# Rearranging the start of an attention and feed-forward block: queues of x, order of the hidden table, the first layer norm and the weight scaling

## What was changed

x's third channel tile of the first half is loaded from ScalarE's DMA queue, ahead of `b1`. On SyncE's queue the small MLP weights and the first third of the q and k weights go ahead of the second half of x. On TensorE the second hidden matmuls `pre1` and all four `ta` steps go ahead of `var0.0`, the spread `rstd0.0` comes right behind it, and `tb0`, `tb1` go ahead of the second half's mean. On ScalarE all six GELU pieces stand ahead of the first square root, with the three squares between the fourth and the fifth; the second table load for GELU is no longer needed. ScalarE scales the weights of k = 1, GpSimd keeps k = 0 and 2, and the semaphore of these weights becomes three. On VectorE both table copies move up behind the first half's normalisation.

```diff
--- before.py
+++ after.py
@@ -88,8 +88,7 @@
 
 
 PE_ORDER = order("""
-    pre0 shift mean0.0 pre1 var0.0 ta0 ta1 mean0.1 rstd0.0 ta2 ta3 qka0.0 tb0 turn qka1.0 tb1 qka0.1 qkb0.0 qkb1.0
-    var0.1 qkb0.1 qkc0.0 rstd0.1 qkc1.0 qkc0.1 qk0.0 qk1.0 qk0.1 qkh1.1 m0.0 qk1.1 qkh0.2 qk0.2 v0 m0.1 m0.2 m0.3
+    pre0 shift pre1 mean0.0 ta0 ta1 ta2 ta3 var0.0 rstd0.0 tb0 tb1 mean0.1 qka0.0 turn qka1.0 qka0.1 qkb0.0 qkb1.0 var0.1 qkb0.1 qkc0.0 rstd0.1 qkc1.0 qkc0.1 qk0.0 qk1.0 qk0.1 qkh1.1 m0.0 qk1.1 qkh0.2 qk0.2 v0 m0.1 m0.2 m0.3
     m0.4 m0.5 qkh1.2 m0.6 qk1.2 m0.7 ct0 m1.0 m1.1 v1 m1.2 s0.0 s0.1 m1.3 m1.4 s0.2 pv0.0 m1.5 m1.6 v2 s0.3 m1.7
     pv0.2 s0.4 m2.0 pv0.1 ct1 m2.1 s0.5 s0.6 m2.2 pv0.3 s0.7 v3 m2.3 m2.4 pv0.5 s1.0 pv0.4 s1.1 m2.5 pv0.6 m2.6 s1.2
     s1.3 pv0.7 s1.4 m2.7 pv1.0 m3.0 s1.5 m3.1 pv1.2 ct2 pv1.1 s1.6 s1.7 m3.2 qkh0.3 m3.3 qk0.3 qkh1.3 qk1.3 m3.4
@@ -306,7 +305,7 @@
     ready = [sem(f"ready{i}") for i in range(len(tiles))]
     free = [sem(f"free{i}") for i in range(len(tiles))]
     names = ("iotas", "pads", "consts", "masks", "w1_in", "b1_in", "mlp2_in", "b2_in", "wqkv_v_in", "vec_in",
-             "coord", "unit_rows", "shift_made", "shift_ready", "hid_ready", "turned", "w1_high", "w1_ready", "tab_ready", "tab_made", "tab_out", "wh_ready", "whv_ready", "wl_ready",
+             "coord", "unit_rows", "shift_made", "shift_ready", "hid_ready", "turned", "w1_high", "w1_ready", "tab_ready", "tab_made", "tab_out", "whv_ready", "wl_ready",
              "cols_ready", "var_ready", "std_ready",
              "pool_added", "xc_ready", "sq_ready", "xs_ready", "sqs_ready", "rstd_ready", "folded", "xn_ready",
              "xh_ready", "xl_pool", "xl_dve", "qh_ready", "ones", "p_ready", "pv_done", "osb_ready", "sums_in",
@@ -319,6 +318,7 @@
     S = {n: sem("s_" + n) for n in names}
     x_in = [[sem(f"x_in{f}{k}") for k in range(KC)] for f in range(2)]
     wqkv_in = [sem(f"wqkv_in{k}") for k in range(KC)]
+    wh_ready = [sem(f"wh_ready{k}") for k in range(KC)]
     raw_in = [sem(f"raw_in{i}") for i in range(2)]
     bias_in, bias_top, bias_low = ([sem(f"bias_{n}{p}") for p in range(PAIRS)] for n in ("in", "top", "low"))
     swap_in = [sem(f"swap_in{p}") for p in range(PAIRS)]
@@ -454,15 +454,16 @@
 
         with nc.allow_non_contiguous_dma(reason="biases by partition"):
             sp.dma_start(w1r, mlp_w1.rearrange("(o k) n -> o k n", o=1)).then_inc(S["w1_in"], 16)
-            for f in range(2):
-                for k in range(KC):
-                    sp.dma_start(t[:, k, half(f)], x_v[:, k, half(f)]).then_inc(x_in[f][k], 16)
+            for k in range(KC - 1):
+                sp.dma_start(t[:, k, half(0)], x_v[:, k, half(0)]).then_inc(x_in[0][k], 16)
             wqkv = qkv_w.rearrange("(k p) n -> p k n", p=P)
-            sp.dma_start(wtmp[:, 0, 0:2 * C], wqkv[:, 0, 0:2 * C]).then_inc(wqkv_in[0], 16)
             sp.wait_ge(S["pads"], 2)
             sp.dma_start(w2p[:, 0, 0:HEADS], mlp_w2[0:P]).then_inc(S["mlp2_in"], 16)
             for hh in range(2):
                 sp.dma_start(w2p[seat(hh), 1, 0:HEADS], mlp_w2[P:MLP]).then_inc(S["mlp2_in"], 16)
+            sp.dma_start(wtmp[:, 0, 0:2 * C], wqkv[:, 0, 0:2 * C]).then_inc(wqkv_in[0], 16)
+            for k in range(KC):
+                sp.dma_start(t[:, k, half(1)], x_v[:, k, half(1)]).then_inc(x_in[1][k], 16)
             for k in range(1, KC):
                 sp.dma_start(wtmp[:, k, 0:2 * C], wqkv[:, k, 0:2 * C]).then_inc(wqkv_in[k], 16)
             sp.wait_ge(S["qkb_pads"], 1)
@@ -567,10 +568,10 @@
         clear(qkb_cs[:, :])
         for hh in range(2):
             shape(qkb_cs[:, PAIRS:], -D - SEAT * hh, [[0, PAIRS]], 1, CS)
-        for k in range(KC):
+        for k in (0, 2):
             src, high, _ = weight_views(k, 0)
             pool.wait_ge(wqkv_in[k], 16)
-            nc.gpsimd.tensor_scalar(high, src, WS, None, ALU.mult).then_inc(S["wh_ready"], 1)
+            nc.gpsimd.tensor_scalar(high, src, WS, None, ALU.mult).then_inc(wh_ready[k], 1)
         nc.gpsimd.memset(v[:, :, :, D:], 1.0).then_inc(S["ones"], 1)
         for f in range(2):
             remainder(pool, nc.gpsimd, 0, f, 0, "xl_pool")
@@ -740,7 +741,7 @@
                 if n // KC != part:
                     continue
                 if (s, p, part) == (0, 0, 0):
-                    pe.wait_ge(S["wh_ready"], k + 1)
+                    pe.wait_ge(wh_ready[k], 1)
                     pe.wait_ge(S["xh_ready"], k + 1)
                 elif (s, p, part) == (0, 0, 1):
                     pe.wait_ge(S["wl_ready"], k + 1)
@@ -1093,6 +1094,7 @@
         for s in free:
             act.sem_inc(s, 1)
 
+        act.dma_start(t[:, KC - 1, half(0)], x_v[:, KC - 1, half(0)]).then_inc(x_in[0][KC - 1], 16)
         act.dma_start(b1r, mlp_b1.rearrange("(o n) -> o n", o=1)).then_inc(S["b1_in"], 16)
 
         def table_of(function):
@@ -1122,14 +1124,17 @@
             hidden_out(q)
         for k in range(KC):
             square(0, 0, k)
+        for q in (4, 5):
+            hidden_out(q)
+        table_of(ACT.Sqrt)
         deviation(0, 0)
-        hidden_out(4)
+        act.wait_ge(wqkv_in[1], 16)
+        src, high, _ = weight_views(1, 0)
+        nc.scalar.activation(high, src, ACT.Copy, scale=WS).then_inc(wh_ready[1], 1)
         for k in range(KC):
             high_part(0, 0, k)
-        hidden_out(5)
         for k in range(KC):
             square(0, 1, k)
-        table_of(ACT.Sqrt)
         deviation(0, 1)
         for k in range(KC):
             high_part(0, 1, k)
@@ -1356,7 +1361,7 @@
         def weights_rest(s):
 
             k, a = PARTS[s]
-            dve.wait_ge(S["whv_ready"], s - KC + 1) if a else dve.wait_ge(S["wh_ready"], s + 1)
+            dve.wait_ge(S["whv_ready"], s - KC + 1) if a else dve.wait_ge(wh_ready[k], 1)
             src, high, low = weight_views(k, a)
             nc.vector.scalar_tensor_tensor(out=low, in0=src, scalar=WS, in1=high, op0=ALU.mult, op1=ALU.subtract)\
                 .then_inc(S["wl_ready"], 1)
@@ -1374,14 +1379,14 @@
         weights_rest(0)
         for k in range(KC):
             normalise(0, 0, k)
+        dve.wait_ge(S["b2_in"], 16 * RT)
+        table_out(0)
+        table_out(1)
         weights_rest(1)
         for k in range(KC):
             centred(0, 1, k)
         weights_rest(2)
-        dve.wait_ge(S["b2_in"], 16 * RT)
-        table_out(0)
         rest(0, 0, 1)
-        table_out(1)
         rest(0, 0, 2)
         dve.wait_ge(S["turned"], 1)
         columns = tiles[PLACE["mean", 0, 1][0]][:, HALF + 2 * HT2:HALF + 2 * HT2 + ROWS + 1]
```

## The program it belongs to

```python
def _relative_bias(h, w, mlp_w1, mlp_b1, mlp_w2, mlp_b2):
    coords = stack(meshgrid(arange(h), arange(w), indexing='ij'), -1).reshape(-1, 2)
    rel = (coords[:, None] - coords[None, :]) / denom          # denom = 31, 31
    hidden = gelu(rel @ mlp_w1 + mlp_b1, approximate=False)    # 192 hidden values
    return transpose(hidden @ mlp_w2 + mlp_b2, (2, 0, 1))      # one table per head, 8 heads

def _ln_c(v, eps=1e-6):                                        # over channels
    return (v - mean(v, axis=1)) / sqrt(var(v, axis=1) + eps)

tokens = _ln_c(x).reshape(b, c, n).transpose(0, 2, 1)
q, k, v = split(tokens @ qkv_w + qkv_b)                        # 8 heads of 48
attn = softmax(q * 48**-0.5 @ k.T + relative_bias)
x = x + (attn @ v) @ proj_w + proj_b
t = tokens_of(x)
t = t + bitlinear(gelu(bitlinear(_ln_t(t), W1, b1)), W2, b2)   # signs of weights, absmax-scaled output
```

## The kernel as it stood

| | us |
|---|---|
| time, median of 3 runs | 352.71 (352.61 to 353.95) |
| the profiled execution's own time | 353.3 |
| its span on the slowest core (core 5) | 351.6 |
| spans of the eight cores | 347.9 to 351.6 |
| TensorE busy | 311.9 (89%) |
| VectorE busy | 260.3 (74%) |
| ScalarE busy | 192.9 (55%) |
| GpSimd busy | 93.5 (27%) |

### Profiler output for the unedited kernel

One profiled execution on the slowest core, in us unless ns is written; L12 is line 12 of the kernel. 1 busy time (PEld: TensorE's weight loads), 2 busy tenths in 40 slices (PEclk: granted clock), 3 DMA queues, 4 the chain that ended last, 5 costly groups with the idle time before them and its releaser, 6 DMA issues.

```text
span 351.6 us, 4751 instructions; the slowest of 8 cores (347.9 to 351.6 us)
## 1 busy us (share of the span) xinstructions
PE 311.9 (89%) x1788; PEld 133.1 (38%) x1788; DVE 260.3 (74%) x402; ACT 192.9 (55%) x255; POOL 93.5 (27%) x91
## 2 busy tenths in 40 slices
PE   5898998866999999999797997987999999899950
PEld 4544443222332323233232333233484554544440
DVE  3537647667989599999996998663739785599956
ACT  5545441106246265659888766986453665697020
POOL 2440300002205004098902698246001010000001
PEclk9559999889999999999999999999989999999995
DMA  6800699990044596947905600000000000000005
GB/s 125 261 20 9 114 210 212 210 196 3 0 64 99 88 204 124 266 83 135 196 0 178 161 0 2 1 2 0 2 0 0 2 0 2 1 1 2 0 0 179
DMA packets 11929, 27.71 MB, mean 79 GB/s; under 512 B 3758, under 2 KB 6594, under 8 KB 11394
## 3 DMA queue, kind: packets, MB, share of 16 engines
q1 hardware_dynamic: 9616, 27.09, 35.1%
q10 hardware_dynamic: 2290, 0.31, 0.6%
HBM read 24.47 MB, written 1.70 MB: 74 GB/s over the span
## 4 chain that ended last, share of the span: by engine, by line
PE 62%; DVE 10%; POOL 10%; ACT 7%; issue 5%; DMA 4%; ACTq 1%; SPq 0%; DVEq 0%; POOLq 0%
PE acc L843 10%; PE ring L938 9%; PE ring L910 9%; PE ring L769 7%; PE ring L824 7%; POOL xn L595 7%; PE ring L890 5%; PE ring L789 3%; PE ring L807 2%; POOL zp L619 2%; DMA t<-x 2%; ACT zp L1023 2%; ACT xn L1060 2%; DMA qk<-ct 2%; DVE ring L1230 2%
## 5 line engine op out<-in xcount | busy, mean ns | idle before, releaser
L1230 DVE CUSTOM_DVE_ANT_1 ring<-ring,bias 128x1024 f32<-128x1024 f32 x64 | 77.7, 1236 | 9.7 <-PE ring L807 8.2
L1023 ACT ACTIVATE zp<-zp 128x1024 f32<-128x1024 f32 x64 | 64.8, 1048 | 16.3 <-DVE zp L1237 10.9
L843 PE MATMUL acc<-zp,v 128*64 128x512 f32 x256 | 67.9, 615 | 4.9 <-ACT zp L1023 4.7
L1237 DVE TENSOR_TENSOR zp<-ring,bias 128x1024 f32<-128x1024 f32 x48 | 57.8, 1220 | 10.4 <-PE ring L824 6.6
L619 POOL TENSOR_TENSOR zp<-zp,bias 128x1024 f32<-128x1024 f32 x16 | 37.8, 2364 | 104.0 <-ACT zp L1016 104.0
L824 PE MATMUL ring<-qk 64*128 64x512 f16 x384 | 49.3, 378 | 3.7 <-DMA qk<-ct 1.9
L824 PEld LDWEIGHTS ring<-qk 64*128 64x128 f16 x384 | 15.7, 94 | 42.7 <-issue 13.3
L910 PE MATMUL ring<-xn,room 128*128 128x512 f16 x144 | 31.7, 379 | 0.0
L1016 ACT ACTIVATE zp<-ring 128x1024 f32<-128x1024 f32 x16 | 16.3, 1020 | 26.7 <-PE ring L824 23.7
L769 PE MATMUL ring<-xn,room 128*128 128x512 f16 x117 | 28.2, 394 | 1.7 <-DVE cm L1230 0.6
L807 PE MATMUL ring<-qk 64*128 64x512 f16 x96 | 26.1, 386 | 2.3 <-DVE cm L1230 1.2
(11 more groups left out here) (170 smaller groups left out, 441.9 us busy)
## 6 DMA issues: line engine op xcount, KB each, us to landing
bias<-tab SPq DMA_DIRECT2D x8, 696.0 KB, 18.9
room<-L_ffn_W SPq DMA_DIRECT2D x2, 2304.0 KB, 11.8
bias<-tab SPq DMA_DIRECT2D x16, 256.0 KB, 14.6
bias<-tab SPq DMA_DIRECT2D x8, 448.0 KB, 8.0
bias<-tab SPq DMA_DIRECT2D x8, 248.0 KB, 6.4
t<-x SPq DMA_DIRECT2D x6, 256.0 KB, 7.0
out<-t SPq DMA_DIRECT2D x5, 256.0 KB, 2.9
room<-L_conv_qkv_w SPq DMA_DIRECT2D x3, 384.0 KB, 6.7
```

Of the source, the lines that this page charges most:

```text
L843: last = nc.tensor.matmul(acc[SEAT * hh:SEAT * (hh + 1), f, :], v[:, j, 2 * p + hh, :], zp[:, (u * NT + j) % Z, hh, :], start=first, stop= ...
L1023: nc.scalar.activation(probs(u, j), probs(u, j), ACT.Exp, scale=SCALE).then_inc(S["p_ready"], 1)
L1230: nc.vector.tensor_tensor_reduce(out=image(buf[:, :]), in0=image(buf[:, :]), in1=max_bias(u, hh, i), scale=1.0, scalar=-3.0e38, op0=ALU.ad ...
L1237: nc.vector.tensor_tensor(lines(probs(u, j)), image(buf[:, :], 2), score_bias(u, j), ALU.add)\
```

## Expected

The prediction took TensorE to bound the kernel, at half clock from 9 to 24 us on the slowest core. Its terms, -1.9 - 0.5 - 1.0 + 1.0, summed to -2.4 us, giving 350.3 us, within 347.8 to 353.2.

## On the chip

The edit saved 0.94% of the run time.

| | before | after |
|---|---|---|
| median of 20 runs, us | 354.31 | 350.44 |
| ratio after to before | | 0.9906 (95% interval 0.9879 to 0.9934) |
| spans of the eight cores, us | 347.9 to 351.6 | 342.2 to 351.0 |
| first v projection starts, mean of the cores, us | 54.65 | 51.81 |
| from there to the end of the span, mean | 295.0 | 294.3 |

The kernel became 0.94% faster, which is 3.3 us. Most of it, 2.84 us, is there when the first v projection starts, and the rest of the kernel keeps it.

A forecast was written before the change was run, and what follows sets the result against it.

The forecast's parts named there:

- pre1 ahead of the first mean, to fill TensorE's idle stretch: Before the first mean TensorE idles 3.88 us; the 1.92 us half hidden table runs there instead of behind it, about -1.9 us.
- what is moved there costs double: On the slowest core TensorE works at half clock from 9 to 24 us, so work moved into that stretch costs double.
- Four table groups ahead of the variance, and the closing of two idle stretches: Table matmuls replace waiting for the squares; waits of 0.76 and 0.83 us before the first projections mostly close, -1.0 us.
- off the path: ScalarE drops one table load and takes one scaling from GpSimd, claimed not to matter for the time; no size given.
- x's last third on a second queue: The channel sum, which waits 2.1 us for x, could end 1 us sooner; counted as -0.5 us.
- b1, the bias of the hidden table, queued behind 256 KB of x: If b1 lands 2 us later, the shifts, first GELU and channel sum slip; counted as +1.0 us.
- The gain is carried to the end whole: The summed early gain of 2.4 us was to reach the kernel's end undiminished.
- the bias table that comes back from HBM: Before the first row maximum, where 0.9 us was waited for it; written sooner now, so it was not to bind.
- The sum of -2.4 us: Total of the early-stage terms: -1.9 - 0.5 - 1.0 + 1.0 us.

## Looking back

### Why the prediction had the time right and a main step of it wrong

The time came out as forecast: 350.4 us measured, 350.3 predicted, and the gain of 0.94% lies beyond the half per cent. That the two numbers meet so closely is luck: the forecast took 2.4 us off 352.71, the median of three runs, while 20 runs of the kernel before gave 354.31 and the gain is 3.3 us. The reasons were only partly those that were given.

**The main cause is TensorE's clock, not gaps that were filled.** On average over the eight cores the first v projection starts 2.84 us earlier (54.65 to 51.81 us). Up to there TensorE's idle time is the same in both kernels (5.69 and 5.74 us), while the busy time lost at the half clock (1.2 GHz instead of 2.4) fell from 7.06 to 3.91 us. The first 24 variance matmuls show it in one row: 5.28 us on seven of eight cores before, 2.84 to 3.35 us on all cores after. That the clock alone can give such a gain is shown by a kernel in which nothing is moved: with 12 useless matmuls (2.94 us) put into the idle stretch before the first mean, and all else as before, the ratio to the kernel before was 0.989 (0.982 to 0.996), no worse than that of the whole change (0.991), and the lost time fell to 3.41 us, though the mean itself started 0.5 us later.

**What brings the clock down.** In the kernel before, TensorE idles 1.9 to 3.9 us ahead of the first mean on every core, and the granted clock falls between 7.4 and 10.7 us. After the change the second half of the hidden table (pre1) lies in that stretch, 1.28 us are left on average, and by the granted clock the first fall comes at 15.0 to 17.4 us on seven cores. The one that falls sooner, core 3 at 11.1 us, is the one with the longest rest (2.23 us). With the 12 matmuls none falls before 13.0 us. The length of the rest alone doesn't decide: behind 1.87 us two cores of the kernel before fell at 8.5 and 10.7 us, and behind 2.03 us a core of the changed kernel kept the clock until 15.0 us. The Trainium skill, TensorE: Matmul & The Clock Gate, section "HAM oscillation — how this bites in real kernels", describes this: waits between groups of matmuls bring the clock back to half, and the work behind them runs cold. The traces agree: behind the waits of 1.9 to 3.9 us the granted clock was 0.50 until 20.9 to 24.9 us on seven cores.

**The step that failed: pre1 ahead of the first mean, to fill TensorE's idle stretch, predicted -1.9 us.** With pre1 put back behind the mean in the changed kernel, the first v projection started 1.12 us later; with pre1 alone moved ahead of the mean in the kernel before, it started 1.53 us earlier. Each is one profiled execution, with an error of 0.5 to 0.6 us in the difference, and in the whole time neither shows: with it put back the kernel took 348.8 and 350.5 us, and moved alone it gave a ratio of 0.998 (0.994 to 1.002). So the step is smaller than predicted, and it does not work as was said. It didn't shorten the idle time in all, which grew by 0.41 us in the second case; it saved 2.07 us of half clock. The prediction had seen the clock ("what is moved there costs double") but took the stretch of half clock from 9 to 24 us as given. It didn't ask whether the moved work would bridge the very idle time that sets it off. In that stretch the granted clock is 0.50 before and 0.77 after on core 5.

**Four table groups ahead of the variance, and the closing of two idle stretches, predicted -1.0 us.** These are the two waits in front of the first projections. The one of 0.76 us closed, but the one of 0.83 us became 1.47 us, and a new one, 0.68 to 1.99 us by core and 1.59 us on average, stands before the spread of the deviation's reciprocal over the partitions (`rstd0.0`), which now has nothing ahead of it. The deviation and its reciprocal alone make a wait of 0.61 us there, as with TensorE's new order in the kernel before. The rest is ScalarE's new order: on core 0 the variance was ready at 15.54 us, and the last two GELUs and the load of the square root's table held the deviation up to 16.96 us. As idle time this step gives nothing. What it gives is again clock: with pre1 moved alone TensorE waits 2.02 us (on core 1) for the squares ahead of the variance, the clock falls there on most cores and the variance takes 4.87 us; in the changed kernel the four groups bridge that wait, and it takes 3.01 us. But it stands on the other parts. TensorE's new order alone, with the loads and ScalarE's order as before, made the kernel 1.6% slower (1.009 to 1.023): TensorE waited 2.12 us for the table's second weights, which landed behind all of x, and 1.59 us for the sixth GELU behind a reloaded table, and lost 7.75 us to the clock. The prediction called ScalarE's rearrangement "off the path"; with TensorE in this order it is on it, on both sides: it removes the wait for the sixth GELU and lengthens the one before the spread. The table load that goes took 1.28 us; the Trainium skill, ScalarE: Activation LUTs, section "What ACT_TABLE_LOAD costs", has about 1283 ns for it, and the trace agrees.

**x's last third on a second queue, predicted -0.5 us.** It gave nothing: the first mean starts at 9.64 us on average, 9.58 before. On the slowest core VectorE's wait for x is gone, but it now comes to this sum later, behind `b1`, so the two cancel. The loads earn their part elsewhere: with the loads alone put back as before, the ratio was 0.994 (0.990 to 0.998) instead of 0.991 and the first v projection came at 53.18 instead of 51.81 us, about half the gain, since TensorE waited up to 2.7 us for the table's second weights ahead of the variance. The prediction had not named those weights.

**b1, the bias of the hidden table, queued behind 256 KB of x, predicted +1.0 us.** The delay was real: its scaling on ScalarE starts at 4.6 to 6.0 us instead of 3.65. The Trainium skill, DMA: Bandwidth & Descriptors, section "Queues, rings and completion order", says that each DMA engine takes a queue's descriptors in their order; the trace agrees, and with `b1` issued first its scaling starts at 4.05 us. The price was wrong on average: with `b1` first the first v projection came at 52.02 us, no earlier than 51.81. A later pre1 lies closer to the mean and leaves less idle time ahead of it (1.28 against 1.83 us), and the clock gives back what the delay takes. On the core where `b1` came last (6.04 us) it was not free: TensorE waited 1.66 us for it, then ran pre1 in 1.90 us and the mean in 2.05 us instead of 1.04 and 1.10 us on core 5, and the first v projection came at 53.88 us, the latest of the eight. With `b1` first the latest came at 53.47 us. Whether the slowest core loses by it isn't settled: the ratio with `b1` first was 0.989 (0.980 to 0.998).

**What held.** The gain is carried to the end whole (295.0 us from the first v projection to the end before, 294.3 after), and the bias table that comes back from HBM doesn't hold up the first row maximum any more. The sum of -2.4 us was near the 2.84 us of the stage because its parts erred in both directions, which is luck too.

**What stays open.** The parts that ScalarE's and VectorE's rearrangement hold of the gain were not run alone. Nor was the scaling of one third of the weights on ScalarE; it lies in a stretch where ScalarE waits for VectorE anyway (19.10 us, with 2.39 us of idle time behind it). Why the clock falls at 15 to 18 us in the changed kernel is open: the variance matmuls and the idle time before the spread both lie there. That idle time is not needed for it. In the kernel before with the 12 matmuls TensorE rests for no more than about 0.5 us at a time between the first mean and the first projection, and the clock still fell at 13.0 to 17.5 us on six cores; the two others stayed at full clock up to 30.3 us, with their first v projection at 50.05 us, in spite of the added work.

### What to carry to other kernels

Before pricing a move on TensorE, split its time into work at full clock, idle time, and busy time at the half clock, by stretch and for every core; here the mean of the first was constant within 0.7 us over seven kernels, the second hardly moved from before to after, and nearly all of the gain was in the third. Check the clock's row against the time that the same matmuls take on another core, since on core 7 of the changed kernel it missed a stretch of half clock. An idle stretch of 2 to 4 us cost more behind it (7.06 us lost) than in it (2.99 us), so it was worth filling with anything, even with matmuls that nobody needs: these gave as much as the whole rearrangement, within the intervals. An order of TensorE that pulls work forward needs that work's loads and its ScalarE inputs pulled forward with it, or it turns a gain of 1% into a loss of 1.6%.

### What the runs showed of the hardware that was not expected

- 2.94 us of added matmuls made the kernel 1.1% faster (0.982 to 0.996): the granted clock from 9 to 24 us was 1.00 on the two best cores, 0.50 to 0.77 in the kernel before.
- The same program on the eight cores of one execution differed by up to 8.8 us (342.2 to 351.0 us in the changed kernel), and the mean granted clock differed with it (0.967 and 0.948). In the early stage alone the lost time ran from 2.91 to 4.88 us.
- On core 7 of the changed kernel matmuls took about twice their time from 6.93 us to the end of the mean (1.90 instead of 1.04 us, 2.05 instead of 1.10 us), while the granted clock's row says 1.00.
- A wait that is moved takes the fall of the clock with it. In the kernel before with pre1 ahead of the mean, the first fall came at 11.2 to 14.1 us on five of eight cores instead of at 7.4 to 10.7 us on all, behind a new wait of 2.02 us (core 1) to 2.27 us (core 5) ahead of the variance.
